# Router stage of a four-stage transformer kernel: weight quantisation moved into the next stage, routing in parts

**Profiler page.** How to read it: one execution, slowest core, us unless ns; L and a number is a source line. 1 busy time by engine, 2 the same in 40 slices (tenths; PEclk the granted TensorE clock), 3 DMA queues, 4 the chain that set the end, 5 groups by cost and what they waited for, 6 DMA issues and landing times. The chain is left out here.

```text
span 978.9 us, 19448 instructions
## 1 busy us (share of the span) xinstructions
PE 893.6 (91%) x6022; PEld 825.6 (84%) x6022; DVE 770.8 (79%) x1610; ACT 544.7 (56%) x1861; POOL 430.3 (44%) x339
## 2 busy tenths in 40 slices
PE   7899999999999968776789999999977899999997
PEld 5789999999999957665689999999965788888896
DVE  3678787777777748989777778778756899999996
ACT  2588788788788812233145555555533555455442
POOL 3343444342333347565353343434433545555543
PEclk9999999999999979896799999999958999999999
DMA  9400100100000050001000000000000000000000
GB/s 294 122 1 1 27 2 1 26 2 1 1 2 1 2 163 1 0 0 12 5 2 0 0 0 0 0 0 0 1 0 1 7 21 16 21 16 20 18 22 33
DMA packets 30131, 20.64 MB, mean 21 GB/s; under 512 B 15052, under 2 KB 28796, under 8 KB 30076
## 3 DMA queue, kind: packets, MB, share of 16 engines
q1 hardware_dynamic: 30076, 19.96, 6.9%
HBM read 15.37 MB, written 4.19 MB: 20 GB/s over the span
## 5 line engine op out<-in xcount | busy, mean ns | idle before, releaser
L598 ACT ACTIVATE sx<-sx,mn 128x77 f32<-128x77 f32 x512 | 176.4, 353 | 14.6 <-DVE mn L715 14.6
L409 POOL TENSOR_TENSOR sx<-sx,rs 128x1232 f32<-128x1232 f32 x32 | 72.0, 2251 | 114.8 <-DVE rs L722 114.8
L598 ACT ACTIVATION_READ_ACCUMULATOR sx<-sx,mn 128x1 f32 x512 | 99.3, 194 | 0.0
L1412 POOL TENSOR_TENSOR q_out<-q_grid,q_scale 128x960 f32<-128x960 f32 (+2 forms) x37 | 59.5, 1608 | 84.5 <-DVE q_grid L1399 84.5
L126 PE MATMUL d_ps_g<-wgu_high,xqT_high 128*128 128x512 f32 (+1 forms) x192 | 76.7, 399 | 9.3 <-DVE xqT_low L1790 9.3
L1613 ACT ACTIVATE c_sx<-c_sx,factor 128x1232 f32<-128x1232 f32 x32 | 42.4, 1326 | 76.2 <-POOL c_sx L1464 76.2
L1464 POOL TENSOR_TENSOR c_sx<-c_sx,c_mn 128x1232 f32<-128x1232 f32 x32 | 72.0, 2250 | 25.4 <-DVE c_mn L1689 25.4
L525 PE MATMUL a_ps_y<-VO_high,pT_high 128*128 128x256 f32 x320 | 81.5, 294 | 0.4 <-ACT pT_high L588 0.4
L1365 POOL TENSOR_TENSOR q_v<-q_in,q_inv 128x960 f32<-128x960 f32 (+2 forms) x37 | 59.4, 1606 | 43.8 <-DVE q_inv L1358 43.8
L1542 PEld LDWEIGHTS c_ps_o<-VB,c_pT 128*128 128x128 f32 (+1 forms) x640 | 76.2, 196 | 1.6 <-issue 1.1
L1542 PE MATMUL c_ps_o<-VB,c_pT 128*128 (+4 forms) x640 | 76.5, 277 | 1.0 <-DVE c_onT_low L1671 1.0
(11 more groups left out here) (228 smaller groups left out, 2758.4 us busy)
## 6 DMA issues: line engine op xcount, KB each, us to landing
X<-in_x SPq DMA_DIRECT2D x4, 1024.0 KB, 9.2
out<-X SPq DMA_DIRECT2D x32, 128.0 KB, 1.7
wnat<-in_ffn_gu SPq DMA_DIRECT2D x1, 1408.0 KB, 7.8
mask<-in_mask_a SPq DMA_DIRECT2D x4, 308.0 KB, 5.3
mask<-in_mask_c SPq DMA_DIRECT2D x4, 308.0 KB, 6.2
X<-in_L_WkT SPq DMA_DIRECT2D x2, 512.0 KB, 5.6
X<-in_L_WvT SPq DMA_DIRECT2D x2, 512.0 KB, 9.6
Wq<-in_L_Wq SPq DMA_DIRECT2D x1, 1024.0 KB, 9.1
```

The source lines that it names most:

```text
L409: nc.gpsimd.tensor_tensor(by_head(sx[:, t % 2, :]), by_head(sx[:, t % 2, :]), rs[:].unsqueeze(2).to_broadcast([P, H, NK]), ALU.mult).then_ ...
L598: op = nc.scalar.activation(s, s, ACT.Exp, bias=mn[:, k:k + 1], scale=-1.0, accum_out=sm[:, k:k + 1])
L1412: nc.gpsimd.tensor_tensor(blocks(span(i, qout[u][:, HALF:])), blocks(span(i, grid[:])), spread(span(i, scale[u][:])), ALU.mult).then_inc(q ...
```

**Old kernel.**

| what | us |
|---|---|
| median of three runs (lowest, highest) | 980.05 (978.69 to 985.27) |
| the profiled execution, its time and its span | 980.6, 978.9 |
| TensorE busy | 893.6 (91%) |
| VectorE busy | 770.8 (79%) |
| ScalarE busy | 544.7 (56%) |
| GpSimd busy | 430.3 (44%) |
| mean granted TensorE clock | 0.962 of full |

**Reference program.**

```python
def _L0_ffn_ref(x, base_W, base_b, shared_A, shared_B, routed_A, routed_B, router_W, router_b):
    ...
    base_out = jnp.einsum('bsi,oi->bso', x, base_W) + base_b
    shared_out = jnp.einsum('bsr,or->bso', jnp.einsum('bsi,ri->bsr', x, shared_A), shared_B)
    logits = jnp.einsum('bsi,ei->bse', x, router_W) + router_b
    gate = jax.nn.softmax(logits, axis=-1)
    topk_w, topk_i = jax.lax.top_k(gate, K)          # K = 2 of E = 6 experts of rank 16
    sparse_w = jnp.sum(jax.nn.one_hot(topk_i, E) * topk_w[..., None], axis=-2)
    sparse_w = sparse_w / (jnp.sum(sparse_w, axis=-1, keepdims=True) + 1e-06)
    h = jnp.einsum('bsi,eri->bser', x, routed_A)
    routed_outs = jnp.einsum('bser,eor->bseo', h, routed_B)
    return base_out + shared_out + jnp.einsum('bseo,bse->bso', routed_outs, sparse_w)

def fp4_quant_dequant(x):                            # over blocks of 16
    scale = jnp.maximum(jnp.max(jnp.abs(xb), axis=-1, keepdims=True) / 6.0, 1e-12)
    xn = xb / scale
    return _GRID[jnp.searchsorted(_MID, jnp.abs(xn))] * jnp.sign(xn) * scale

def _L1_ffn_ref(x, w_gate, w_up, w_down):            # weights (704, 256), (704, 256), (256, 704)
    gate = fp4_linear(x, w_gate)                     # fp4_linear quantises x and w
    return fp4_linear(jax.nn.silu(gate) * fp4_linear(x, w_up), w_down)
...
x = x + _L0_xattn_ref(_layernorm(x), ctx, ...)
x = x + _L0_ffn_ref(_layernorm(x), ...)
x = x + _L1_xattn_ref(_layernorm(x), ctx, ctx, ...)
out = x + _L1_ffn_ref(_layernorm(x), ...)
```

**Patch.** The quantising, transposing and splitting of stage d's weights leaves stage b. In stage c each step of two tiles does one unit of 128 x 256 weights (16 units and a half one), its operations placed between those of the attention on all engines but the DMA queues; the layout of the weights on the chip changes to units. In stage b ScalarE normalises (with a bias and a scale for each tile) in place of VectorE, routing is done in three parts (pairs 0 to 5, 6 to 10, 11 to 15), the first two while products of later pairs run, and the low-rank products of the first pairs are placed among the dense products of the last. The loads of stage b's weights are issued in stage a into a buffer that holds Wq before. The loops of stage b are written out in full. The raw weights of stage d are loaded in one transfer, behind the other loads of stage b. Stage d gets a small copy on the chip of the half unit at its start.

```diff
+                    sp.wait_ge(m_done, B * NM)
+                    sp.dma_start(WB, d["ffn0_in"].rearrange("(c p) n -> p c n", p=P)).then_inc(ld_b, 16)
...
+        UNITS = GU + FC - 1
+        wff = [place(held_c, "wff_" + n, [P, UNITS + 1, D], FP32R) for n in ("high", "low")]
...
+            PARTS = [(0, 6), (6, 11), (11, PAIR)]
+            ROUTE_AT = [PARTS[0][1], PARTS[1][1], PAIR]
+            UP_AT = 10
+            EARLY_UPS = PAIR - UP_AT
...
-                        pool.wait_ge(w_out, SMALL + n + 1)
-                        nc.gpsimd.tensor_tensor(low, part(whole[n % 2], low), high, ALU.subtract).then_inc(low_done, 1)
+                    bias(4)
+                    pool.wait_ge(kT_split, 2)
+                    for j in range(5, PAIR):
+                        bias(j)
...
+                    for j in range(PAIR):
+                        if j + 2 < PAIR:
+                            transpose_pair(j + 2, j % 2)
+                        product_pair(j, j % 2)
+                        if j == 1:
+                            keys()
+                        if j == 3:
+                            out_row()
+                        if j in (4, 5):
+                            value_rows(j - 4)
+                        if j >= UP_AT - 1:
+                            hidden(j - UP_AT + 1)
+                        if j >= UP_AT:
+                            up_product(j - UP_AT)
+                    for k in range(EARLY_UPS, PAIR):
...
+                        if k + 1 < PAIR and not late:
+                            hidden(k + 1)
+                        up_product(k)
+                        if late:
+                            hidden(k + 1)

...
                     def front(j, u):
...
+                            act.wait_ge(xT_done, j - 1)
+                        for n in range(2):
+                            t = 2 * j + n
+                            op = nc.scalar.activation(xn2[u][:, n, :], X[:, t, :], ACT.Identity, bias=shift[:, t:t + 1],
+                                                      scale=rstd[:, t:t + 1])
+                        op.then_inc(xn_ready, 1)
...
+                    for j in range(PAIR):
+                        dense(j, j % 2)
+                        if j == 1:
+                            dve.wait_ge(rstd_done, 2)
+                            nc.vector.scalar_tensor_tensor(out=shift[:, REST], in0=mean[:, REST], scalar=-1.0, in1=rstd[:, REST],
+                                                           op0=ALU.mult, op1=ALU.mult).then_inc(shift_b, 1)
...
+                        for n in range(len(PARTS) - 1):
+                            if j == ROUTE_AT[n]:
+                                shifted_logits(n)
+                            if j == ROUTE_AT[n] + 1:
+                                first_expert(n)
+                            if j == ROUTE_AT[n] + 2:
+                                second_expert(n)
+                        if j > UP_AT:
+                            ranks(j - UP_AT - 1)
...
+                    n = len(PARTS) - 1
+                    shifted_logits(n)
+                    ranks(EARLY_UPS - 1)
+                    first_expert(n)
+                    ranks(EARLY_UPS)
+                    second_expert(n)
+                    for k in range(EARLY_UPS - 1, PAIR):
+                        if k >= EARLY_UPS + 1:
+                            ranks(k)
+                        if 2 * k < MOST.stop:
+                            statistics(k)
+                        if 2 * k == FIRST_C.stop:
...
+                        def divide_weights(k):
+                            pool.wait_ge(w_below_done, k + 1)
+                            nc.gpsimd.tensor_tensor(blocks(piece(k)), blocks(piece(k)), spread(w_inv(k)), ALU.mult).then_inc(w_v_done, 1)
...
+                        def rescale_weights(k):
+                            pool.wait_ge(w_grid_done, k + 1)
+                            if later(k):
+                                pool.wait_ge(turned_done, k)
+                            nc.gpsimd.tensor_tensor(blocks(w_q(0, piece_len(k))), blocks(w_big(k)), spread(w_scale(k)),
...
+                            rows = HALF if is_tile(k, UNITS) else P
+                            pool.wait_ge(whole_out, k + 1)
+                            nc.gpsimd.tensor_tensor(unit(wff[1], k)[0:rows, :], w_whole[0:rows, :], unit(wff[0], k)[0:rows, :],
...

...
+                            if is_tile(k, UNITS):
+                                pe.wait_ge(pT_out, 3 * T)
+                            else:
+                                pe.wait_ge(x_done, 2 * k + 1)
+                            for c in range(DC):
+                                a = (D if is_tile(k, UNITS) else 0) + c * n
+                                mm = nc.tensor.transpose(ps[0:rows, c * P:(c + 1) * P], w_q(a, a + n), ident[:])
+                            mm.then_inc(turned_done, 1)
...
+                            if u == 1 and valid(k - 1, UNITS):
+                                turn_weights(k - 1)
...
+                            if u == 1 and valid(k - 1, UNITS):
+                                pe.wait_ge(whole_out, k)
...
+                        def enlarge_weights(k):
+                            act.wait_ge(w_v_done, k + 1)
+                            nc.scalar.activation(w_big(k), piece(k), ACT.Abs, scale=ROUND).then_inc(w_big_done, 1)
...
+                        def high_weights(k):
...
+                            act.wait_ge(turned_done, k + 1)
+                            nc.scalar.activation(unit(wff[0], k)[0:rows, :], ps, ACT.Copy)
+                            if later(k):
+                                act.wait_ge(low_done, k)
+                            nc.scalar.activation(w_whole[0:rows, :], ps, ACT.Copy).then_inc(whole_out, 1)
...
+                        def step(t, u, k):
...
                             if valid(t):
                                 masked_scores(t, u)
+                            if first:
+                                weight_maxima(k)
                             if valid(t - 2):
                                 low_out(t - 2)
+                            if first:
+                                weight_scales(k)
                             if valid(t + 2):
                                 front(t + 2)
+                            if first:
+                                weight_reciprocals(k)
                             if valid(t):
                                 minima(t, u)
+                            if first:
+                                weight_factors(k)
                             if valid(t + 1):
                                 low_q(t + 1)
+                            if second:
+                                weight_sums(k)
                             if is_tile(t, T):
                                 block_maxima(dve, -4, 0)
                                 reciprocals(dve, -4, 0)
@@ -1732,25 +1844,28 @@
...
                                 for k in range(REST.start + t * G, REST.start + (t + 1) * G):
                                     op = nc.vector.bn_stats(stats[:, k, :], X[:, k, :])
                                 op.then_inc(stats_b, 1)
...
+                    sp.wait_ge(low_done, UNITS + 1)
+                    sp.dma_start(wff[0][HALF:P, UNITS, :].bitcast(FP32), wff[1][0:HALF, UNITS, :].bitcast(FP32)).then_inc(ld_twice, 16)
                     with sp.Fori(0, T) as t:
...
```

More of the change, by code:

```diff
@@ L800, in build @@
             xnT2 = [place(tmp, f"xnT2_{n}", [P, 2, DC, P]) for n in range(2)]
[L801 to L804, removed]
+            hT = [place(tmp, f"hT{n}", [LR, 2, P]) for n in range(2)]
             kT, kT_high = (place(tmp, "c_kT" + n, [P, DC, B * NK], t) for n, t in (("", FP32), ("_high", FP32R)))
@@ L841, in build @@
[L841 to L858, removed]
+            l_done, small_done, small_out, high_done = sem("b_l_done"), sem("b_small_done"), sem("b_small_out"), sem("high_done")
@@ L945, in _ @@
                     nc.gpsimd.tensor_tensor(kT[:], kT[:], kT_high[:], ALU.subtract).then_inc(kT_split, 1)
[L946 to L950, removed]
+                    bias(3)
                     nc.gpsimd.memset(VB[:], 0.0).then_inc(vb_ready, 1)
+                    pool.wait_ge(own_done, 6)
                     pool.wait_ge(vb_ready, 1)
@@ L969, in _ @@
                 def _(pe):
[L970 to L975, removed]
                     def transpose_pair(j, u):
                         pe.wait_ge(xn_ready, j + 1)
-                        if not isinstance(j, int) or j >= 2:
+                        if j >= 2:
                             pe.wait_ge(xT_out, j - 1)
@@ L997, in product_pair, with keys @@
                                                           start=(c == 0), stop=(c == DC - 1))
-                        mm.then_inc(b_done, 1)
-                    pe.wait_ge(ld_b, LD_B)
-                    transpose_pair(0, 0)
-                    transpose_pair(1, 1)
-                    step(0)
```

(92 more changed lines are left out.)

533 lines of the change are left out of this document (265 added, 268 removed).

**Effect.** Slower: a run takes 1.5% more time than it did.

| | before | after |
|---|---|---|
| median, us (lowest to highest) | 980.7 (978.7 to 985.3) | 995.7 (990.2 to 997.9) |
| ratio, 95% interval | | 1.0146 (1.0116 to 1.0175) |
| profiled execution, span, us | 978.9 | 988.1 |

The change made the kernel 15 us slower by the medians, outside the range that was predicted.

What follows compares the result with a forecast made beforehand. VectorE was taken to set stage b's pace, TensorE to bound it after the change and stage c already. 38 us less in b and 17 us more in c and d gave net 21 us less: 959 us, range 943 to 972 us.

Steps and rivals of the forecast that it cites:

- 38 us less in the router stage (b): Stage b: VectorE would be done at about 440 us and not at 478 us, 38 us less.
- 17 us more in the second attention (c) and at the start of the last stage: Stages c and d: 34 transposes about 5 us, TensorE's waits some 9 us, start of stage d about 3 us.
- 5 us for 34 transposes: Stage c: TensorE gets 34 more transposes, about 5 us, at 41.2 us for 290.
- 9 us for waits of TensorE for a fuller VectorE: Stage c: six more VectorE instructions bring a two-tile step to 13.8 us; TensorE sometimes waits, some 9 us over 16 steps.
- 3 us at the start of the last stage: Start of stage d: the half unit and the last splits, with their copy, cost about 3 us.
- The relief of VectorE: Stage b: VectorE, busy 73.2 of 88 us, loses the normalising, 21.8 us, and weight work, largest group 11.7 us.
- the wait of 6.1 us for the load: Stage b: the 6.1 us wait of TensorE's first transposes for the load would go.
- 24 us were predicted: End of stage b: the last routing part (5 of 16 pairs) and closing sums take 24 us in place of 40.
- The step that failed: Stage b: TensorE bounds what is left; its 65.1 us from 351 us on end the products at 416 us.
- The strongest way to the other side: Stage c bound by weight work or waits, two-tile step 2.5 us longer, stage d waits: 985 us; slower by over 1%: 0.05.
- the 90 us predicted: Stage b: starting at about 350 us, VectorE would be done with it at about 440 us.

**Why the prediction was wrong.**

The forecast was 959 us, 21 us less than before, from two terms: 38 us less in the router stage (b), and 17 us more in the second attention (c) and at the start of the last stage. The kernel took 995.7 us, 15 us more than before. The profiled executions differ by 9.2 us: 3.1 us less in the router stage, 14.3 us more up to the first gate product of the last stage, 2.0 us less elsewhere.

**The cost in stage c was about right in sum, and not in its parts.** Predicted were 5 us for 34 transposes, 9 us for waits of TensorE for a fuller VectorE, and 3 us at the start of the last stage. Measured were 11.1 us over the tiles (0.68 us in each step of two tiles), 0.6 us in the filling, 2.6 us between the last tile and the first gate product, and 1.1 us less behind it: 13.2 us in all. The 9 us of waits for VectorE are the mis-sized part. TensorE's idle time between 490 and 660 us did not grow (3.0 us before, 2.3 us after). One VectorE sum with both operands in SBUF took 1.79 us beside a GpSimd subtraction, in place of 0.41 us; with that sum moved to where GpSimd idles, and one ScalarE instruction moved along with it, the step of two tiles went from 15.06 to 14.82 us, which is some 4 us over 16 steps. The other 0.44 us of a step stay; about 0.4 us is what the two transposes of a step take by an estimate from their row (5.0 us for 26), and no run shows it apart.

**The relief of VectorE came, and the end of the stage took what was said.** VectorE's busy time between 350 and 438 us fell from 73.2 to 44.4 us; the wait of 6.1 us for the load went. From the last dense sum to the first instruction of stage c the changed kernel took 22.8 us (451.7 to 474.5 us), where 24 us were predicted.

**The step that failed** is this one: "What is left is bound by TensorE: its 65.1 us from 351 us on give an estimated end of the products at 416 us". The last dense sum came at 451.7 us, 36 us later. The sentence took TensorE's busy time before the change as the length of a stretch once the known limit, VectorE's work, was gone. It put TensorE's idle time at nothing, and in the changed kernel that was 28.2 of 102.1 us (21.2 of 84.6 us before the change). The largest waits are the first four for the bank of the low-rank products, 12.2 us together, one of 7.7 us, one of 6.2 us for the first part of the routing, and 3.0 us for the normalising. It also left out the low-rank work that the change itself moves into the stretch: 10.1 us of TensorE's 73.8. The stage took 124.9 us in place of 128.0.

**The main cause of the measured outcome** is the placing of the first low-rank products among the dense products. The first six of them go through one PSUM bank, and VectorE empties it only after the dense sum of the product that TensorE has just finished, and after that step's piece of routing. So the two engines take turns where they should overlap; TensorE waited 13.5 us in five waits for it. With all low-rank products behind the dense ones, and nothing else of the change undone, the kernel took 970.4 us, against 995.7 us with the change and 980 us before it, and the stage 108.1 us in place of 124.9. The dense sums were done 23 us sooner, and the rest of the stage took 6 us more. (Of the 25 us between the medians, the profiled executions place 13.0; runs of one and the same kernel differ by up to 10 us.) With the products left where they are and only VectorE's sum moved ahead of the dense sum, the waits fell to 2.7 us, the stage to 112.2 us and the kernel to 982.4 us. With the stage that short, the price of the weights in stage c is paid from the gain; with the change as it stands there is hardly a gain to pay it from, and the kernel is slower by about that price.

**The second cause, no smaller once the first is gone,** is GpSimd's unbroken row of two-operand instructions, which now meets small two-operand work of VectorE, the first part of the routing above all. A VectorE sum of 256 columns stood for 16.29 us, until GpSimd paused. With that sum reading PSUM it took 0.41 us, but the next VectorE instruction with two SBUF operands then stood for 6.51 us, so that this repair brought 2.6 us of the stage (992.1 us). With this repair and the low-rank sums ahead of the dense sums the kernel took 979.0 us. Only when five of the eight blocks of keys that GpSimd lays out for stage c were also moved behind the first part of the routing did the stage take 99.5 us in place of 109.2, and the kernel 969.2 us. So from 112.2 us, with the low-rank sums ahead alone, the row sum from PSUM and the moved blocks together bring 12.7 us of the stage, as much as the low-rank sums ahead brought before them. The Trainium skill, "SBUF — State Buffer", section "Who interferes with whom", states that a VectorE instruction with two SBUF inputs contends with a GpSimd instruction that reads SBUF, and one with at most one SBUF input, outside its two-port modes, does not. The traces agree (16.29 and 6.51 us against 0.69 us for the sums with a PSUM operand).

**The strongest way to the other side, as it was given** (stage c bound by the weight work, each step 2.5 us longer, 985 us), did not happen: the step got 0.68 us longer. The slower outcome came from stage b, which that sentence took as safe.

**What stays open.** Whether placing low-rank products early is worth anything once its waits are gone: with none early and nothing else repaired the kernel took 970.4 us, with six early and all three repairs 969.2 us, and no run has none early together with the moved GpSimd blocks. Nor does a run have the moved blocks without the other two repairs. The best variant's stage b is still 9.5 us above the 90 us predicted; its trace has waits of TensorE of 5.9, 4.3, 3.8 and 2.2 us, which no run took away. And executions of one and the same kernel lie up to 10 us apart (968 to 979 us in the variant without early low-rank products); where in the kernel that spread arises is open.

**What to carry to other kernels.**

When work is placed between two engines' steps, write down for each shared buffer who frees it, and behind what that engine does so in its own order. A single buffer that is freed behind the sum of the step just finished makes the engines take turns, and moving one instruction ahead of that sum was worth 13 us here.

The busy time of an engine in a stretch is no estimate of its length after the bound is removed, unless the new order leaves it no waits. Count the waits that the new order creates, and the work that it moves into the stretch, with the same care as what it removes.

Before giving VectorE small dependent work, look at what GpSimd does at that time. Work with both operands in SBUF belongs where GpSimd pauses, or GpSimd's work belongs elsewhere.

**What the runs showed of the hardware that was not expected.**

A VectorE instruction with two SBUF operands can stand for much longer than one GpSimd instruction. The 16.29 us ran beside 14 GpSimd instructions of about 1.2 us, one behind the other with no gap, and ended only when GpSimd waited for another engine; with the row sum taken from PSUM the 6.51 us of the next such instruction ended in the same way, at GpSimd's next pause. The Trainium skill, "SBUF — State Buffer", section "SBUF: two separate sides", states that whichever of the two instructions starts first gets the shared ports for the whole instruction and that the other fully blocks. The traces agree that VectorE is blocked, and in these two places they show a wait over many instructions in place of one.

It is not so in every unbroken row. Another row of GpSimd in the changed kernel, six instructions from 398.08 to 405.31 us without a gap, begins

```profile
398.08 1.27 POOL L896 TENSOR_TENSOR X<-X,work 128x512 f32<-128x512 f32 x1 [1.32 <-ACT xn L1061]
399.31 1.22 POOL L902 TENSOR_TENSOR KB_high<-c_kT_high,own_k 128x616 fp32r<-128x616 f32 x1
400.49 1.22 POOL L902 TENSOR_TENSOR KB_low<-c_kT,own_k 128x616 fp32r<-128x616 f32 x1
```

and beside it VectorE did this:

```profile
398.11 1.33 DVE L1166 TENSOR_TENSOR e<-e,rank 128x72 f32<-128x72 f32 x1
399.47 0.23 DVE L1167 TENSOR_REDUCE r<-e 128x12 f32<-128x72 f32 x1
399.74 0.88 DVE L1168 TENSOR_TENSOR o<-rank,r 128x72 f32<-128x72 f32 x1
```

The sums and products of 72 columns with two SBUF operands took 0.3 to 1.3 us in place of 0.23 us, and those of 398.11 and 399.74 us ended 0.13 us after the next GpSimd instruction had begun (399.44 against 399.31 us, 400.62 against 400.49 us). So here VectorE did get its turn between two GpSimd instructions. What tells the long hold-ups from the short ones no run here shows.

A long wait costs TensorE more than its length: the granted clock between 350 and 438 us was 0.84 of full with the change (0.88 before it), and the eight narrow products behind a wait of 7.7 us took 2.03 us, where eight of them took 1.05 us while TensorE had been kept busy.
